# Weights multiplied by weights ahead of the context in the first two attention layers

**Profiler page.** How to read it: one execution, slowest core, us unless ns; L and a number is a source line. 1 busy time by engine, 2 the same in 40 slices (tenths; PEclk the granted TensorE clock), 3 DMA queues, 4 the chain that set the end, 5 groups by cost and what they waited for, 6 DMA issues and landing times.

```text
span 491.7 us, 10956 instructions
## 1 busy us (share of the span) xinstructions
PE 467.9 (95%) x3891; PEld 333.7 (68%) x3895; DVE 336.6 (68%) x934; ACT 261.8 (53%) x915; POOL 106.1 (22%) x231
## 2 busy tenths in 40 slices
PE   8999999999999999998999999997999998999976
PEld 4655688888888888886833344785967674666653
DVE  1555878888999888887764443677975556667633
ACT  3444787888877777766700122415865333444431
POOL 1000011111224222320020001034226011244332
PEclk9999999999999999999999999999999999999999
DMA  8910400000000000001354532340000000000000
GB/s 218 320 63 3 171 1 2 1 2 2 2 1 2 1 1 1 3 0 52 108 157 170 162 107 66 98 117 1 1 1 1 1 1 1 4 3 2 3 24 23
DMA packets 12886, 23.35 MB, mean 47 GB/s; under 512 B 2016, under 2 KB 5056, under 8 KB 12448
## 3 DMA queue, kind: packets, MB, share of 16 engines
q1 hardware_dynamic: 12432, 22.33, 14.6%
q10 hardware_dynamic: 400, 0.31, 0.2%
HBM read 22.05 MB, written 0.59 MB: 46 GB/s over the span
## 4 chain that ended last, share of the span: by engine, by line
PE 83%; DVE 8%; ACT 3%; issue 3%; POOL 3%; POOLq 0%; ACTq 0%; DVEq 0%
PE psum L598 14%; PE psum L668 11%; PE psum L648 6%; PE psum L1180 5%; PE psum L1597 3%; PE psum L1183 3%; PE psum L1511 3%; PE psum L669 3%; PE psum L1498 3%; PE psum L286 2%; PE psum L1360 2%; PE psum L309 2%; PE psum L1690 2%; PE psum L1733 2%; PE psum L323 2%
## 5 line engine op out<-in xcount | busy, mean ns | idle before, releaser
L623 ACT ACTIVATE E<-psum,nm 128x154 f32<-128x154 f32 x288 | 110.2, 394 | 49.2 <-DVE nm L613 26.2
L598 PE MATMUL psum<-G,xT 128*128 128x308 f32 x256 | 82.5, 428 | 0.0
L668 PE MATMUL psum<-VOM,PT 128*128 128x128 f32 x576 | 76.4, 275 | 0.5 <-DVE X L687 0.4
L668 PEld LDWEIGHTS psum<-VOM,PT 128*128 128x128 f32 x576 | 70.0, 192 | 1.0 <-DVE X L687 1.0
L623 ACT ACTIVATION_READ_ACCUMULATOR E<-psum,nm 128x1 f32 x288 | 60.1, 209 | 0.0
L635 DVE TENSOR_TENSOR NM<-E,rr 128x512 f32<-128x512 f32 x72 | 50.0, 694 | 2.5
L655 ACT ACTIVATE PT<-psum 128x640 f32<-128x640 f32 x72 | 50.5, 702 | 1.6 <-PE psum L649 1.6
L598 PEld LDWEIGHTS psum<-G,xT 128*128 128x128 f32 x256 | 41.8, 191 | 10.5 <-issue 5.8
L648 PE MATMUL psum<-cf_sb,NM 128*128 128x128 f32 x288 | 43.7, 274 | 3.8 <-ACT PT L655 2.3
L648 PEld LDWEIGHTS psum<-cf_sb,NM 128*128 128x128 f32 x288 | 34.0, 141 | 19.0 <-issue 9.1
L217 POOL TENSOR_SCALAR ve<-mv 128x1 f32<-128x1 f32 x40 | 8.8, 219 | 143.7 <-DVE mv L213 142.9
(11 more groups left out here) (274 smaller groups left out, 903.6 us busy)
## 6 DMA issues: line engine op xcount, KB each, us to landing
VOM<-r_rows SPq DMA_DIRECT2D x32, 256.0 KB, 3.6
VOM<-r_rows SPq DMA_DIRECT2D x32, 128.0 KB, 3.0
w_sb<-in_w SPq DMA_DIRECT2D x1, 2056.0 KB, 7.2
w_sb<-in_w SPq DMA_DIRECT2D x1, 1610.0 KB, 12.3
w_sb<-in_w SPq DMA_DIRECT2D x1, 1024.0 KB, 10.0
w_sb<-in_w SPq DMA_DIRECT2D x5, 192.0 KB, 7.2
w_sb<-in_w SPq DMA_DIRECT2D x3, 256.0 KB, 6.7
X<-in_x SPq DMA_DIRECT2D x1, 512.0 KB, 12.2
```

Of the source, the lines that this page charges most:

```text
L598: mm = pe.matmul(dst, lhs, G[l % 2][:, t // TPB, h:h + 2, :], start=True, stop=(l != 1))
L623: a = act.activation(E[:, u % 2, j, 0:KEYS], sview(u)[j // 2][:, (j % 2) * KEYS:(j % 2 + 1) * KEYS], ACT.Exp, bias=nm[:, u % 2, j:j + 1], ...
L668: pe.matmul(o, PT[:, u % 2, j, :], VOM[l % 2][:, t // TPB, 4 * g + j, :], start=(g == 0 and j == 0), stop=False)
```

**Old kernel.**

| | before |
|---|---|
| median of 3 runs | 494.37 us (492.51 to 494.65) |
| the profiled execution's own time | 493.45 us |
| its span in the trace | 491.7 us |
| PE (TensorE matmul) busy | 467.9 us, 95% |
| DVE (VectorE) busy | 336.6 us, 68% |
| ACT (ScalarE) busy | 261.8 us, 53% |
| granted TensorE clock | 0.999 of full speed |
| share of PE in the chain that ended last | 83% |

**Task.**

```python
def _L0_xattn_ref(x, context, Wq, Wk, Wv, Wo, bo):      # HEADS 16, DIM_HEAD 64
    q = (x @ Wq).reshape(B, Nq, h, dh)
    k = (context @ Wk).reshape(B, Nk, h, dh)
    v = (context @ Wv).reshape(B, Nk, h, dh)
    scores = jnp.einsum('bqhd,bkhd->bhqk', q, k) * scale
    attn = jax.nn.softmax(scores, axis=-1)
    out = jnp.einsum('bhqk,bkhd->bqhd', attn, v).reshape(B, Nq, h * dh)
    return out @ Wo + bo
# _L1_xattn_ref: the same with Wkv in one array, a layer norm with gamma and beta, and a mask
x = x + jnp.tanh(g_xattn[0]) * _L0_xattn_ref(_layernorm(x), ctx_768, L0_xattn_Wq, L0_xattn_Wk, L0_xattn_Wv, L0_xattn_Wo, L0_xattn_bo)
x = x + jnp.tanh(g_ffn[0]) * _L0_ffn_ref(_layernorm(x), L0_ffn_weight, L0_ffn_bias)
x = x + jnp.tanh(g_xattn[1]) * _L1_xattn_ref(_layernorm(x), ctx_768, L1_xattn_ln_gamma, L1_xattn_ln_beta, ...)
# ... two more layers
```

**Patch.** For each head, Wk and Wq are multiplied first (QK, 96 x 128), and then QK by the context; Wv and Wo are multiplied first (VW, 96 x 128), and then the context by VW. The work goes by four units of eight heads, with copies to sbuf of 1,024 and 616 elements in a partition. Key and value weights are laid out transposed, with the 64 numbers of a head over half the partitions; layer 0's come in halves on two queues. The removed functions stand in the kernel above.

```diff
 W128_GROUPS = [
-    [("ffn0T", 128), ("gamma", 1), ("beta", 1), ("wqT0", 1024), ("wo0", 1024)],
-    [("wqT1", 1024), ("wo1", 1024)],
+    [("ffn0T", 128), ("gamma", 1), ("beta", 1), ("wqT0", 1024), ("wkT0", 768), ("wvT0", 768), ("wo0", 1024)],
+    [("wqT1", 1024), ("wkT1", 768), ("wvT1", 768), ("wo1", 1024)],
     [("sim", 16), ("qk", NE * 128), ("v", NE * 64), ("o", 1024)],
     [("wq2", 128), ("wo2", 128), ("wq3", 128), ("wo3", 128), ("bq3", 1), ("bk3", 1), ("muR", 1), ("muK", 1),
      ("router", 16), ("up", 1152), ("down", 1152), ("wr", 128), ("wk", 128), ("wv", 128)],
...
-W96_ITEMS = [("ctx", B * KPAD), ("wk0", 1024), ("wv0", 1024), ("wk1", 1024), ("wv1", 1024),
-             ("wk2", 128), ("wv2", 128), ("wk3", 128), ("wv3", 128)]
+NW128_SB = max(GROUP_AT[2], NW128 + GROUP_SHIFT[3])
+W96_ITEMS = [("ctx", B * KPAD), ("wk2", 128), ("wv2", 128), ("wk3", 128), ("wv3", 128)]
 NW96 = _lay(W96, W96_ITEMS)
 NROWS = _lay(ROWS, [("g", 8), ("bo0", C), ("bo1", C), ("bo2", C), ("bo3", C), ("ffn_bias", C), ("gates", NE), ("bv3", C)])
...
-    at = W96["wk0"][0]
-    ys, PC, PCT, ge = (w96_sb[:, at + i * 2 * SEQ:at + (i + 1) * 2 * SEQ].rearrange("p (s n) -> p s n", s=2) for i in range(4))
+    ys, PC, PCT, ge = (scratch[:, i * 2 * SEQ:(i + 1) * 2 * SEQ].rearrange("p (s n) -> p s n", s=2) for i in range(4))
+    QK, VW = (scratch[0:CTX, i * 4 * SEQ:(i + 1) * 4 * SEQ].rearrange("p (s h c) -> p s h c", s=2, c=C) for i in range(2))
...
-    KV0 = [0, 8, 16, 17, 18]
-
-    WARM, WARM2 = 7, 2
+    G_READY = [8, 16, 17, 18]
+    WARM, WARM2 = 7, 3
     warm = sb("warm", [P, 512], BF16)
...
+    def unit_of(u):
+        return divmod(u, 2)
+    def pe_qk(pe, u):
+        l, part = unit_of(u)
+        if l == 0:
+            pe.wait_ge(in_qk0[part], 32)
+        else:
+            pe.wait_ge(in_w[1], 16)
+        if u == 1:
+            pe.wait_ge(S["qk_sb"], 1)
+        if u >= 2:
+            pe.wait_ge(S["vw_sb"], u)
+        for m in range(4):
+            blk = 4 * part + m
+            for j in range(2):
+                r = slice(64 * j, 64 * j + 64)
+                mm = pe.matmul(bank[6 + j][0:CTX, m * C:(m + 1) * C], w(f"wkT{l}", CTX, CTX * blk)[r, :], w(f"wqT{l}", C, C * blk)[r, :],
+                               start=True, stop=True)
+        mm.then_inc(S["qk_psum"], 1)
+    def act_qk(act, u):
+        l, part = unit_of(u)
+        act.wait_ge(S["qk_psum"], u + 1)
+        if u >= 2:
+            act.wait_ge(S["g_psum"], 4 * (u - 1))
+        act.activation(QK[:, u % 2, :, :].rearrange("p (m j) c -> p j m c", j=2), psum[0:CTX, 6:8, :].rearrange("p j (m c) -> p j m c", c=C),
+                       ACT.Copy, scale=SCALE[l]).then_inc(S["qk_sb"], 1)
+    def vw_bank(u):
+        return 6 if u else 4
+    def pe_vw(pe, u):
+        l, part = unit_of(u)
+        if l == 0:
+            pe.wait_ge(in_vw0[part], 32)
+        if u:
+            pe.wait_ge(S["qk_sb"], u + 1)
+        for m in range(4):
+            blk = 4 * part + m
+            for j in range(2):
+                r = slice(64 * j, 64 * j + 64)
+                mm = pe.matmul(bank[vw_bank(u) + j][0:CTX, m * C:(m + 1) * C], w(f"wvT{l}", CTX, CTX * blk)[r, :], w(f"wo{l}", C, C * blk)[r, :],
+                               start=True, stop=True)
+        mm.then_inc(S["vw_psum"], 1)
+    def dve_vw(dve, u):
+        dve.wait_ge(S["vw_psum"], u + 1)
+        if u >= 2:
+            dve.wait_ge(S["vo_psum"], 3 * (u - 1))
+        dve.tensor_copy(VW[:, u % 2, :, :].rearrange("p (m j) c -> p j m c", j=2),
+                        psum[0:CTX, vw_bank(u):vw_bank(u) + 2, :].rearrange("p j (m c) -> p j m c", c=C)).then_inc(S["vw_sb"], 1)
+    def pe_keys(pe, u, n):
+        i = 4 * u + n
+        if i == 0:
+            pe.wait_ge(in_96[0], 16)
+        if n == 0:
+            pe.wait_ge(S["qk_sb"], u + 1)
+        if i >= 2:
+            pe.wait_ge(S["g_sb"], i - 1)
+        ctx = wc("ctx").rearrange("p (b k) -> p b k", b=B)[:, :, 0:KEYS]
+        for j in range(2):
+            mm = pe.matmul(bank[2 * (n % 2) + j][:, 0:B * KEYS], QK[:, u % 2, 2 * n + j, :], ctx, start=True, stop=True)
+        mm.then_inc(S["g_psum"], 1)
+    def act_keys(act, u, n):
+        l, part = unit_of(u)
+        act.wait_ge(S["g_psum"], 4 * u + n + 1)
+        at = 8 * part + 2 * n
+        act.activation(G[l][:, :, at:at + 2, :].rearrange("p b j k -> p j b k"),
+                       psum[:, 2 * (n % 2):2 * (n % 2) + 2, 0:B * KEYS].rearrange("p j (b k) -> p j b k", b=B), ACT.Copy).then_inc(S["g_sb"], 1)
+    def pe_values(pe, u, q):
+        if q == 0:
+            pe.wait_ge(S["vw_sb"], u + 1)
+            if u:
+                pe.wait_ge(S["vor_sb"], u)
+        else:
+            pe.wait_ge(S["vom_sb"], 2 * u + 1)
+        for b in range(B):
+            mm = pe.matmul(bank[4 + b][:, :], wc("ctx", P, b * KPAD), VW[:, u % 2, 4 * q:4 * q + 4, :], start=True, stop=True)
+        mm.then_inc(S["vo_psum"], 1)
+    def dve_values(dve, u, q):
+        l, part = unit_of(u)
+        dve.wait_ge(S["vo_psum"], 3 * u + q + 1)
+        at = 8 * part + 4 * q
+        dve.tensor_copy(VOM[l][:, :, at:at + 4, :], psum[:, 4:6, :].rearrange("p b (h c) -> p b h c", c=C)).then_inc(S["vom_sb"], 1)
+    def pe_rest(pe, u):
+        pe.wait_ge(S["vom_sb"], 2 * u + 2)
+        for b in range(B):
+            for j in range(4):
+                mm = pe.matmul(bank[4][32 * j:32 * j + 32, 2 * b * C:2 * (b + 1) * C], wc("ctx", KREM, b * KPAD + P), VW[:, u % 2, j::4, :],
+                               start=True, stop=True)
+        mm.then_inc(S["vo_psum"], 1)
+    def act_rest(act, u):
+        l, part = unit_of(u)
+        act.wait_ge(S["vo_psum"], 3 * u + 3)
+        act.activation(VOR[l][:, :, 2 * part:2 * part + 2, :], bank[4][:, :].rearrange("p (b g c) -> p b g c", b=B, g=2),
+                       ACT.Copy).then_inc(S["vor_sb"], 1)
     def pe_pre16(pe):
...
         pe.wait_ge(S["warm_ready"], 1)
         for i in range(WARM):
-            pe.matmul(bank[7][:, :], warm[:, 0:P], warm[:, :], start=True, stop=True)
-        kv(0)
+            pe.matmul(bank[1][:, :], warm[:, 0:P], warm[:, :], start=True, stop=True)
+        pe_qk(pe, 0)
         for i in range(WARM2):
...
+            pe.matmul(bank[1][:, :], warm[:, 0:P], warm[:, :], start=True, stop=True)
+        pe_vw(pe, 0)
+        for u in range(3):
+            pe_keys(pe, u, 0)
+            pe_values(pe, u, 0)
+            pe_keys(pe, u, 1)
+            pe_qk(pe, u + 1)
+            pe_keys(pe, u, 2)
+            pe_values(pe, u, 1)
+            pe_vw(pe, u + 1)
+            pe_keys(pe, u, 3)
+            pe_rest(pe, u)
+        pe_keys(pe, 3, 0)
+        pe_keys(pe, 3, 1)
+        pe.wait_ge(in_c, 32)
+        pe_xT(pe, 0, 0)
+        pe_keys(pe, 3, 2)
+        pe_keys(pe, 3, 3)
+        pe_values(pe, 3, 0)
+        pe.wait_ge(S["g_sb"], 15)
         pe_scores(pe, 0, 0, 0)
-        vo_main(PAIRS - 1)
-        vo_rest(PAIRS - 1)
+        pe_values(pe, 3, 1)
         pe.wait_ge(S["g_sb"], 16)
         pe_scores(pe, 0, 0, 1)
+        pe_rest(pe, 3)
     def act_pre16(act):
...
+        act_qk(act, 0)
+        for u in range(3):
+            act_keys(act, u, 0)
+            if u == 1:
                 act.wait_ge(in_rows, 16)
                 act.activation(tg[:, :], row("g"), ACT.Tanh).then_inc(S["tg_ready"], 1)
+            if u == 2:
                 act.activation(sg[:, :], row("gates"), ACT.Exp, scale=-1.0).then_inc(S["sg_e"], 1)
+            act_keys(act, u, 1)
+            act_qk(act, u + 1)
+            act_keys(act, u, 2)
+            act_keys(act, u, 3)
+            act_rest(act, u)
+        act_keys(act, 3, 0)
+        act_keys(act, 3, 1)
+        act_xT(act, 0, 0)
+        act_keys(act, 3, 2)
+        act_keys(act, 3, 3)
         for half in range(2):
             act_exp(act, 0, 0, 0, half=half)
-        vor(PAIRS - 1)
+        act_rest(act, 3)
...
     def dve_pre16(dve):
...
+        dve_vw(dve, 0)
+        for u in range(3):
+            dve_values(dve, u, 0)
+            if u == 1:
+                dve_setup(dve, 2)
+            if u == 2:
+                dve_setup(dve, 4)
+            dve_values(dve, u, 1)
+            dve_vw(dve, u + 1)
+            if u == 1:
+                dve_setup(dve, 3)
+                prepare(dve, "dve", [0], -4)
+            if u == 2:
+                dve_setup(dve, 1)
+                prepare(dve, "dve", [0], -3)
+        dve_setup(dve, 0)
+        dve_values(dve, 3, 0)
         prepare(dve, "dve", [0], 0)
         dve_max(dve, 0, 0, 0)
-        vom(PAIRS - 1)
-
-
-
-    KM0 = [0, 0, 0, 2]
+        dve_values(dve, 3, 1)
...
-            def load96(i, *spans):
-                for lo, n in spans:
-                    sp.dma_start(w96_sb[0:CTX, lo:lo + n], w96[:, lo:lo + n]).then_inc(in_96[i], 16)
-            k0, v0, k1_, v1_, rest = (W96[n][0] for n in ("wk0", "wv0", "wk1", "wv1", "wk2"))
-
-            def load0(name, sem_, at, to):
+            def load0(name, at, to, signal):
```

(113 more changed lines are left out.)

**Effect.** New time over old: 1.0031, so close to no change.

| | before | after |
|---|---|---|
| median | 493.93 us (20 runs, 492.51 to 494.90) | 495.01 us (20 runs, 494.41 to 496.98) |
| ratio | | 1.0031, 95% interval 1.0020 to 1.0042 |
| span of the profiled execution | 491.7 us | 495.1 us |
| its granted clock | 0.999 | 0.997 |

By the ratio the kernel became slower by 0.3%, about 1.5 us; the two medians lie 1.1 us apart.

The account below looks back on a forecast made before the run. The prediction took TensorE's matmul stream to bound the first stage. To 494.4 us it added 4.4 for four units and took off 1.5 (last rest 1.0, early waits 0.5): 497.3 us, range 494.6 to 500.4.

Parts of the forecast that it names:

- TensorE sets the pace of the stage: First stage, weights and context of two layers: lasts as long as its matmuls stream; eight heads cost 10.78 us before.
- copies hide under it: First stage: evictions of 1,024 elements were to hide under TensorE's products; ScalarE and VectorE only follow.
- A unit of eight heads at 11.9 us: First stage after the change: eight heads take 11.9 us, 1.1 us more per unit, 4.4 us over four.
- The eight key products: In a unit of the first stage: two passes of 308 columns take 0.63 us, so eight products about 5.0 us.
- the eight passes of the values: In a unit of the first stage: eight passes of 512 columns at 0.48 us each, 3.9 us.
- the two products of weights: In a unit of the first stage: weights times weights, twice sixteen 128-column passes at 0.99 us, 2.0 us.
- the rest 1.00 for 1.0: In a unit of the first stage: sixteen passes on 32-column strips, four abreast, about 1.0 us at 256 columns.
- fewer instructions do not help: First stage: fewer instructions save nothing, since the values contract 96 rows and no longer share the array by halves.
- 1.0 us given back by moving the last rest: End of the first stage: the last rest moves behind the first scores, which gives back 1.0 us.
- 0.5 us from fewer early waits: Early in the first stage: larger units have fewer waits, 0.5 us back, although the first product needs two weight halves.
- The path to the other side: First stage: 512-column passes nearer 0.43 us and closed gaps take some 3.5 us off, ending at 493.8 us; faster 0.05.

**Why the prediction was wrong.**

The main cause of the measured slowdown: the changed first stage streams more columns through TensorE than it saves in changes of the array's form. TensorE sets the pace there, and eight heads went from 10.78 to 11.29 us, 0.51 more, 2.0 us if each of the four units costs as much. Two prices, estimated from the first six orders of the work below, account for all seven to within 0.1 us: 0.84 ns for a column of a pass (four passes of 512 columns, one behind the other, take 1.71 us) and 0.19 us for each change between the full array, halves of 64 rows and strips of 32 columns (six changes more, for the same products, took 1.1 us more). Columns are counted in passes, two for each f32 product, with products that share the array counted once:

| eight heads | columns of a pass | changes | 2 x columns x 0.84 ns + changes x 0.19 us | measured |
|---|---|---|---|---|
| before | 5,232 | 10 | 10.69 | 10.78 |
| after | 6,048 | 6 | 11.30 | 11.29 |
| only the value half changed | 5,536 | 9 | 11.01 | 11.03 |
| only the key half changed | 5,744 | 9 | 11.36 | 11.40 |
| after, weights product for the keys twice | 6,560 | 6 | 12.16 | 12.17 |
| after, key products two groups at a time | 6,048 | 6 | 11.30 | 11.28 |
| after, weights product for the keys in four places | 6,048 | 12 | 12.44 | 12.39 |

The last line was forecast from the others, at 12.4 us. So the change adds 816 columns, 1.37 us, and takes away four changes of form, 0.76 us: 0.61 by these prices, where 0.51 was measured. Most of it is the key half: before, query weights times keys shared the array by halves and cost as many columns as one full product, and the changed kernel keeps that sum (eight products of 308 columns, 2,464, as before) and adds the product of the weights, 512 columns, on top. The values add the other 304. With the key half alone changed the kernel took 2.2 us more than before at the full clock, with the value half alone 0.7 us.

Point by point:

- That TensorE sets the pace of the stage, and that copies hide under it: right for the steady part. With each product of key weights and query weights done twice, eight heads took 0.88 us longer and the kernel 2.9 us more than after, at the full clock. At the end of the stage copies did show (see the last rest, below).
- A unit of eight heads at 11.9 us, 1.1 over before, 4.4 us for four: the sign was right, the size twice too large. This is the step that failed: the unit measured 11.29 us, 0.51 over, 2.0 for four. Two terms of its sum were too high. The eight key products were put at 5.0 us and took 4.65, the eight passes of the values at 3.9 and took 3.52; the two products of weights took 2.12 for 2.0, the rest 1.00 for 1.0. Both prices came from rows that hold more than columns. A pass of 512 columns was put at 0.48 us, the busy time of a line divided by its count, and the busy time of a group holds its modelled end: four such passes show as 1.88 us busy, but the next piece starts after 1.71. A pass of 308 columns was put at 0.31 us from two passes next to a change of form; in the changed order mostly four passes share one such neighbour.
- That fewer instructions do not help: incomplete. No run varied their number alone, but here fewer pieces also mean fewer changes of form, ten to six, and the sum had no term for them; by the price above they saved 0.76 us in eight heads.
- That the values carry the cost, since they no longer share the array by halves: wrong in the main. Changing only their half added 0.25 us to eight heads, changing only the keys' 0.62.
- 1.0 us given back by moving the last rest (the products for the last 26 keys) behind the first scores: given back and lost again. TensorE reached the end of the second scores only 0.9 us later than before, but from there to the first product with the softmax it took 5.72 us where before it was 4.73. Two things held the exponentials up in between: VectorE's maximum of the scores, which it made behind its copy of the last values and which ended 1.2 us after them, and then for 0.7 us ScalarE's copy of the rest, which stood ahead of them. With the last rest ahead of the second scores again, and only the value half changed, the distance was 4.73 us as before; no run moved the rest alone.
- 0.5 us from fewer early waits: not measured by itself. The first product with the softmax came 1.85 us later, where the four units account for about 2.0, so that start and end together gave back 0.2 us instead of 1.5; in that, the first product of the stage began 0.47 us later (4.62 against 4.15 us), after a wait of 0.26 us for its loads.
- The sum was 2.9 us, the measured difference 1.5 (1.7 at the full clock). The units were put 2.4 us too high and what comes back 1.3 too high, so the two errors partly cancel, which is luck: with the right amount coming back and the same units the sum would have been 498.6 us. The median of 495.01 us lies near the lower end of the range of 494.6 to 500.4. The kernel ended within half a per cent, which had a chance of 0.38 against 0.57 for slower.
- The path to the other side that was named, passes of 512 columns near 0.43 us and gaps that close, 3.5 us in all, which would have undone the loss: its price came true, but the values and the keys together were only 0.7 us cheaper in a unit than in the sum, and the products of weights 0.1 dearer, 2.4 us in all over four units; so the kernel stayed slower.

The Trainium skill, in TensorEngine Tiling (Array Packing), section Tiling Modes, says that changing the tiling mode, not merely the tile, drains TensorE. The traces agree that the change of form has a price, 0.19 us here: six changes more for the same products cost 1.1 us in eight heads, while a new order with the same six cost nothing. What TensorE does in these 0.19 us no row shows.

**What to carry to other kernels.**

Where TensorE streams without gaps, as in this stage, price a reordering of products by two counts: the columns of all passes, with products that share the array counted once, and the changes between forms of the array (full, halves, strips). Take the price of a column from the starts of passes of one form that follow each other, not from a line's busy time over its count. A product of weights done ahead pays only if it takes columns out of what follows; here the keys' later products stayed as they were in columns, and the new product came on top.

**What the runs showed of the hardware.**

In the middle of both kernels TensorE waits for a gate that VectorE computes, 1.91 us in both profiles. The products that end this wait, before:

```profile
227.30 0.60 PE L1007 MATMUL psum<-cf_sb,RW 128*16 128x128 f32 x4 [1.91 <-DVE RW L1113]
```

And after, with scores of the same form right behind and further on:

```profile
229.14 1.02 PE L1028 MATMUL psum<-cf_sb,RW 128*16 128x128 f32 x4 [1.91 <-DVE RW L1134]
229.96 1.23 PE L620 MATMUL psum<-G,xT 128*128 128x308 f32 x2
230.98 0.47 PE L622 MATMUL psum<-maskb,cb_sb 128*128 128x308 bf16 x1
...
234.07 0.68 PE L620 MATMUL psum<-G,xT 128*128 128x308 f32 x2
234.59 0.29 PE L622 MATMUL psum<-maskb,cb_sb 128*128 128x308 bf16 x1
```

In the profile of after the clock fell to its lower level behind the wait. The windows view of after, on PE alone (stretch, length, busy time and instructions, granted clock, DMA share, GB/s):

```profile
225.00:230.00 5.00, 2.97 (x20) 0.89 0.00 0
230.00:235.00 5.00, 5.00 (x27) 0.77 0.21 73
235.00:240.00 5.00, 5.00 (x40) 1.00 0.72 248
```

Two scores passes took 230.98 - 229.96 = 1.02 us where two others took 234.59 - 234.07 = 0.52, 1.2 GHz instead of 2.4, and 1.5 us were lost. In the profile of before the same wait left the clock at 1.00, and the gate's products took 0.60 us. Where the clock fell, the granted clock of the whole execution is 0.997: in 6 of 20 executions after, in 11 of 37 before, in 6 of 12 with only the value half changed, in 2 of 10 with the keys two groups at a time and in none of the other 14. So nothing shows that the change brings it.
